# Reordering the first tile of a windowed and latent attention kernel on one Trainium2 core

## The chip, the cores and the metric

The kernel runs on one NeuronCore of a Trainium2 chip. The core has five engines that run their own instruction streams and meet at semaphores: TensorE (PE, matrix multiply), VectorE (DVE), ScalarE (ACT), GpSimd (POOL) and SyncE (SP, which here only issues DMAs). Each engine executes its instructions strictly in the order in which they are written. The metric is the device time of one execution in microseconds (us), the median of several runs.

## What is computed

The input x is 4 sequences of 512 tokens of 128 numbers. Cut to what matters here:

```
Q, K, V   = x @ wq, x @ wk, x @ wv            # 16 heads of 8
local     = softmax(Q K' / sqrt(8), window of 32 back) V
GQ        = x @ wgq                           # 8 latent heads of 8
GK, GV    = mean over 8 tokens of x @ wgk, x @ wgv   # 64 latents
rem       = softmax(GQ GK' / sqrt(8), only latents at or before) GV @ r_out_w
out       = sigmoid(gate_l(Q)) * local + sigmoid(gate_r(Q)) * rem
x         = layernorm(x + out @ w_out)
x         = layernorm(x + mean of two experts picked by a hash of x)
```

## The kernel before

The 2048 tokens are 16 tiles of 128 (`T` = 16; a sequence `b` has `KT_` = 4 tiles). One loop over `t`, written out on every engine, works on tile t: its scores, maxima and exponentials (`Pr`), and at the same time on what is left of tiles t-1 to t-3 (turning `Pr`, weighing the values, gates, projection, first layer norm). After that loop come the sorting of tokens by expert and a loop over expert tiles, which the change does not touch.

Each engine's order is the order of the code. There is no scheduler. What one engine hands to another goes over a semaphore.

The scores of a tile lie in two PSUM tiles: `bS[0]` holds local pair 0 (called a, j = 0) at both ends and the latent scores (l, j = 2) between them, `bS[1]` holds local pair 1 (b, j = 1). On PE, `score_latent` (L1042) writes l, `score_rows` (L1017 and the masks, L1024) writes a and b. On DVE, `largest` takes the maximum of each part (L723 for a and b, L728 for l). On PE, `take_off` subtracts it (L1056 for a and b, L1063 for l). On ACT, `exp` makes `Pr` (L589 for a and b, L593 for l). a and l share a bank, so each of these steps on one waits for both.

Projections go through one PSUM bank, `bJ`. `fill(use)` on PE writes it, `take(use)` on ACT copies it out. The table `pj` numbers the uses in order, and `fill` waits until the use before it has been taken (`pj_free`). Around tile 0 the uses of `bJ` are, in this order: V of tile 0 (fill L993; taken by two `Vx` copies at L565 and `gex` at L570), xT of sequence 1 (transposes of x, fill L942, taken at L540), K of sequence 1 (fill L953, taken at L542). The earlier projections of sequence 0 (xT, WT, K, WG, Q, GQ, G) have banks of their own, `early_bank`; G ends with L981 and is taken by ACT as `GKs` (L575) and `GVr` (L576). POOL's `expand_gk` makes from them `GKx` (L437, needed by the latent scores) and `GVx` (L443). DVE makes the expanded keys `Kx` of sequence 0, and `latent_masks(q)` (L684, L686) writes constant parts of `GQT` and `GKx` for a sequence.

On PE an iteration t ends with `fill(K, b+1)` where k = 0, and iteration t+1 begins with `turn(t, 0)` (L1074, `Pr` transposed into `bT`).

Of the kernel before, what the change touches and what calls it, by code (L numbers as in the profile page):

```python
# [18 lines left out]
def bass_windowed_latent_attention_hash_moe(  # L19
# [7 lines left out]
    NL = 64  # L27
    CH = S // NL
# [6 lines left out]
    T = NB * KT_  # L35
# [11 lines left out]
    with ExitStack() as ctx:  # L47
# [6 lines left out]
        def sem(name):  # L54
            return ctx.enter_context(nc.semaphore(name))
# [120 lines left out]
        pj_free = sem("pj_free")  # L176
        kx_done = sem("kx_done")
        gk_done = sem("gk_done")
        gv_done = sem("gv_done")
        xp_done = sem("xp_done")  # L180
        gates_ok = sem("gates_ok")
# [171 lines left out]
        def _(pool):  # L353
# [76 lines left out]
                       slot4[:], 4).then_inc(kx_done, 1)  # L430

            def expand_gk(b):
                pool.wait_ge(pj_free, pj[("G", b)] + 1)
                q = b % 2
                for m in (slice(0, 1), slice(1, KT_)):
                    n = m.stop - m.start
                    nc.gpsimd.tensor_tensor(  # L437
                        GKx[0:LD, q, m, :, :],
                        GKs[0:LD, q, m.start * LB:m.stop * LB].rearrange("p (m l) -> p m l", l=LB).unsqueeze(2).to_broadcast(
                            [LD, n, LH, LB]),  # L440
                        blk16[0:LD, 0:LH].unsqueeze(1).unsqueeze(3).to_broadcast([LD, n, LH, LB]),
                        ALU.mult).then_inc(gk_done, 1)
                nc.gpsimd.tensor_tensor(  # L443
                    GVx[:, q, :, :, 0:2 * HD],
                    GVr[:].rearrange("p (m a c) -> p m a c", m=KT_, a=LP),
                    headmask[:].rearrange("p (a c) -> p a c", a=LP).unsqueeze(1).to_broadcast([P, KT_, LP, 2 * HD]),
                    ALU.mult).then_inc(gv_done, 1)
# [81 lines left out]
        def _(act):  # L529
# [3 lines left out]
            def take(use):  # L533

                kind, n = use
                act.wait_ge(pj_ready, pj[use] + 1)
                q = n % 2
                src = early_bank.get(use, bJ)
                if kind == "xT":
                    i = nc.scalar.copy(xT[:, q, W:], src[:])  # L540
                elif kind == "K":
                    i = nc.scalar.copy(KT[:, q, :], src[:])  # L542
                elif kind == "WT":
                    i = nc.scalar.copy(wqT[:], src[:, 0:P])
                elif kind == "WG":
                    i = nc.scalar.copy(wvg[:, :, 2 * W:VG], src[:, 0:2 * H].unsqueeze(1).to_broadcast([P, 2, 2 * H]))
                elif kind == "Q":
                    i = nc.scalar.copy(QT[:, q, :], src[:])
                elif kind == "GQ":
                    i = nc.scalar.copy(GQT[0:LD, q, :], src[0:LD, :])  # L550
                elif kind == "B":
                    i = nc.scalar.copy(b1c[:], bJ[:, 0:E * FC])
                elif kind == "R":
                    if n >= 1:
                        act.wait_ge(placed, n)
                    m = (len(chunks[n]) + 1) * E
                    i = nc.scalar.copy(ranks[:].rearrange("p k e -> p (k e)")[:, 0:m], bJ[:, 0:m])
                elif kind == "V":
                    if n >= 2:
                        act.wait_ge(pv_done, 3 * (n - 1))  # L560
                    for c in range(2):
                        h = slice(64 * c, 64 * c + 64)
                        e = 2 * W + (1 - c) * 2 * H
                        at = (1 - c) * VG
                        nc.scalar.copy(Vx[h, q, :, :, c * HD:(c + 1) * HD],  # L565
                                       bJ[h, at:at + BLK * e].rearrange("p (n e) -> p n e", e=e)[:, :, 0:2 * W].rearrange(
                                           "p n (a d) -> p n a d", d=HD))
                    if n >= 2:
                        act.wait_ge(gates_ok, n - 1)
                    i = nc.scalar.activation(gex[:, q, :], bJ[:, GO:GO + 2 * H], ACT.Exp, scale=-1.0)  # L570
                else:
                    if n >= 1:
                        act.wait_ge(gk_done, 2 * n)
                        act.wait_ge(gv_done, n)
                    nc.scalar.mul(GKs[:, q, :], src[:, 0:NL], 1.0 / CH)  # L575
                    i = nc.scalar.copy(GVr[:], src[:, NL:NL + KT_ * LD])  # L576
                i.then_inc(pj_free, 1)

# [32 lines left out]
            for t in range(T + 3):  # L611
                if t >= 3:
                    act.wait_ge(attT_up, t - 2)
                    nc.scalar.copy(attT[:], aT).then_inc(attT_out, 1)
                for j in range(2):
                    if 1 <= t <= T:
                        turned_copy(t - 1, j)
                if t < T:
                    take(("V", t))
                if 2 <= t < T + 2:  # L620
                    act.wait_ge(remT_up, t - 1)
                    nc.scalar.copy(remT[:], rT).then_inc(remT_out, 1)
                if 1 <= t <= T:
                    turned_copy(t - 1, 2)
                if t < T:
                    exp(t, 0)
                for use in behind_latent(t):
                    take(use)
                if t < T:
                    exp(t, 2)  # L630
                    exp(t, 1)
                for use in behind_remote(t) + behind_weighing(t):
                    take(use)
# [20 lines left out]
        def _(dve):  # L654
# [179 lines left out]
            dve.wait_ge(heads_ok, 1)  # L834
            for o in (slice(0, P), slice(P, S)):
                expand(nc.vector, Kx[:, 0, :, W + o.start:W + o.stop], KT[:, 0, o], slot4[:], 4).then_inc(kx_done, 1)
            latent_masks(1)
            for t in range(T + 3):
                b, k = divmod(t, KT_)
                if 2 <= t < T + 2:  # L840
                    normalise(t - 2)
                if t < T:
                    largest(t, 2)
                    largest(t, 0)
                if t >= 3:
                    residual(t - 3)
                if t < T:
                    largest(t, 1)
                    if k == 1 and b + 1 < NB:
                        pooled(b + 1)  # L850
                    gates(t)
                if 2 <= t < T + 2:
                    gate(t - 2)
                if k == 3 and 1 <= b < NB:
                    mark_rounded(b - 1)
                    mark_truncated(b - 1)
                if (k == 0 and 2 <= b < NB) or t == T - 1:
                    mark_group(b - 2 if t < T - 1 else NB - 2)
                if (k == 1 and 2 <= b < NB) or t == T:
                    place(b - 2)  # L860
                if t == T + 1:
                    mark(NB - 1)
# [56 lines left out]
        def _(pe):  # L919
# [77 lines left out]
            def score_rows(t):  # L997
# [14 lines left out]
                for i in range(BLK):  # L1012
                    o = k * P + i * W
                    for g in range(BLK):
                        j, z = divmod(g, 2)
                        opens = j == 1 or (z == 1 and k < 2)
                        mm(bS[j][i * W:(i + 1) * W, z * 768:z * 768 + 256],  # L1017
                           QT[g * W:(g + 1) * W, q, o:o + W], Kx[g * W:(g + 1) * W, q, :, o:o + 2 * W],
                           start=opens, stop=False, skip_group_check=True)
# [10 lines left out]
            def score_latent(t):  # L1030
# [9 lines left out]
                for m in range(0, k + 1, 2):  # L1040
                    n = min(2, k + 1 - m)
                    last = mm(bS[0][:, 256 + m * P:256 + (m + n) * P], GQT[:, b % 2, k * P:(k + 1) * P],  # L1042
                              GKx[:, b % 2, m:m + n, :, :].rearrange("p m h l -> p (m h l)"),
                              start=True, stop=False, skip_group_check=True)
                last.then_inc(scores[2], 1)

            def take_off(t, j):

                if t == 0 and j == 2:
                    pe.wait_ge(minus_ok, 1)  # L1050
                pe.wait_ge(maxed[j], t + 1)
                if j != 1:
# [53 lines left out]
            for t in range(T + 3):  # L1106

                if 1 <= t <= T:
                    turn(t - 1, 0)
                if t == 0:  # L1110
                    pe.wait_ge(wv_ok, 2)
                    pe.wait_ge(pj_free, pj[("WG", 0)] + 1)
                    fill(("V", 0))
                if t < T:
                    score_latent(t)
                if t >= 3:
                    pe.wait_ge(gated, t - 2)
                    nc.tensor.transpose(aT, att[:], ident[:]).then_inc(attT_up, 1)
                if t < T:
                    score_rows(t)  # L1120
                if t >= 3:
                    pe.wait_ge(attT_out, t - 2)
# [17 lines left out]
                    take_off(t, 0)  # L1140
                for use in behind_latent(t):
                    fill(use)
                if t < T:
                    take_off(t, 1)
                if 2 <= t < T + 2:
                    if t == 2:
# [72 lines left out]
```

## Time and profile before

| what | value |
|---|---|
| median of 3 runs | 253.03 us (252.87 to 253.67) |
| the profiled execution's own time | 251.15 us |
| its span | 249.4 us |
| PE busy | 209.9 us, 84% of the span |
| DVE, ACT, POOL busy | 154.7, 116.9, 120.8 us |
| chain that ended last: PE, DMA, issue, DVE | 50%, 20%, 11%, 8% |

The profiled execution is one run. Its span begins with the first instruction and ends with the last; 1.75 us lie around it. All times below are us from the span's start. The attention loop takes the first 135 us or so, the expert loop the stretch from 155 us on. Tile 0 and its projections lie in the first 17 us.

### The profile page before, as it was taken

How to read it: one execution, taken by the hardware profiler on the slowest of the kernel's cores; microseconds unless marked ns; L12 is line 12 of the kernel's file. 1: busy time of each engine (PE TensorE's matmuls, PEld its weight loads, DVE VectorE, ACT ScalarE, POOL GpSimd, SP SyncE). 2: the span in 40 equal slices, each digit the busy share in tenths (PEclk: the TensorE clock that was granted, in tenths of full speed). 3: DMA queues.
4: the chain of work that ended last, by engine and by line, in shares of the span. 5: the costliest groups of instructions: out<-in, count | busy, mean ns of one | idle time of the engine just before them, and what ended most of it. 6: DMA issues, size and time to landing. Idle time of an engine off the chain costs nothing.

```text
span 249.4 us, 10125 instructions
## 1 busy us (share of the span) xinstructions
PE 209.9 (84%) x3630; PEld 181.3 (73%) x3630; DVE 154.7 (62%) x535; ACT 116.9 (47%) x342; POOL 120.8 (48%) x218
## 2 busy tenths in 40 slices
PE   6979999999998899999976200999999999999930
PEld 6646878769876586787864100999999999999930
DVE  7636467768788576887685840265665656556640
ACT  3546637676765564556662000254354355345310
POOL 6451044645532345554446673145465566556551
PEclk9999999999999999999998555799999999999995
DMA  3130120321232303300000011112112112112100
GB/s 97 53 110 24 46 91 3 84 63 58 60 88 87 85 6 97 100 13 15 13 13 15 21 54 43 32 43 56 53 53 53 47 52 59 39 33 58 33 21 7
DMA packets 17894, 12.32 MB, mean 49 GB/s; under 512 B 2639, under 2 KB 16179, under 8 KB 17856
## 3 DMA queue, kind: packets, MB, share of 16 engines
q1 hardware_dynamic: 16288, 9.55, 14.6%
q0 software_dynamic: 1280, 2.11, 2.4%
q8 instruction: 26, 0.43, 0.7%
q10 hardware_dynamic: 288, 0.13, 0.2%
q14 instruction: 12, 0.10, 0.1%
HBM read 9.15 MB, written 3.16 MB: 49 GB/s over the span
## 4 chain that ended last, share of the span: by engine, by line
PE 50%; DMA 20%; issue 11%; DVE 8%; POOL 3%; POOLq 3%; ACT 2%; SPq 0%; DVEq 0%; ACTq 0%
DMA out<-yo,idx 18%; PE bT L1074 7%; PE bV L1089 4%; PE bS L1017 4%; PE bS L1042 4%; PE bJ L993 3%; PE bS L1056 2%; PE bV L1096 2%; PE bS L1024 2%; PE bS L1174 2%; PE bL L1149 2%; PE bL L1123 2%; POOL idx L520 2%; PE bL L1135 2%; PE bV L1183 1%
## 5 line engine op out<-in xcount | busy, mean ns | idle before, releaser
L645 ACT ACTIVATE ha<-bS,b1c 128x128 f32<-128x128 f32 x88 | 25.1, 368 | 56.8 <-PE bS L1174 42.1
L602 ACT COPY PTs<-bT 128x512 f32<-128x512 f32 (+3 forms) x48 | 25.8, 538 | 20.5 <-PE bT L1074 20.4
L504 POOL DMA_INDIRECT out<-yo,idx x22 | 24.9, 1132 | 20.1 <-POOL idx L520 17.2
L452 POOL TENSOR_SCALAR rstd<-mv 128x1 f32<-128x1 f32 x16 | 3.8, 235 | 51.8 <-DVE mv L768 51.8
L1074 PE MATMUL bT<-ident,Pr 128*128 128x128 f32 x168 | 26.6, 275 | 1.2 <-issue 1.1
L1174 PE MATMUL bS<-xsT,w_s 128*128 128x128 f32 x176 | 24.5, 284 | 0.5 <-DVE xsT L883 0.5
L1074 PEld LDWEIGHTS bT<-ident,Pr 128*128 128x128 f32 x168 | 19.7, 143 | 5.2 <-issue 4.7
L1190 PE MATMUL bV<-w_s,hb 128*128 128x128 f32 x176 | 23.3, 275 | 0.0
L1183 PE MATMUL bV<-w_s,ha 128*128 128x128 f32 x176 | 23.2, 275 | 0.0
L1174 PEld LDWEIGHTS bS<-xsT,w_s 128*128 128x128 f32 x176 | 22.2, 198 | 0.9 <-issue 0.8
L900 DVE TENSOR_SCALAR hb<-bT,b1c 128x128 f32<-128x128 f32 x44 | 13.4, 347 | 14.7 <-issue 9.2
L723 DVE TENSOR_REDUCE mx<-bS 128x8 bf16<-128x512 f32 x32 | 21.4, 677 | 0.0
L1183 PEld LDWEIGHTS bV<-w_s,ha 128*128 128x128 f32 x176 | 21.4, 192 | 0.0
L1190 PEld LDWEIGHTS bV<-w_s,hb 128*128 128x128 f32 x176 | 21.4, 192 | 0.0
L589 ACT ACTIVATE Pr<-bS 128x512 f32<-128x512 f32 x32 | 20.0, 624 | 2.6 <-PE bS L1056 2.6
L728 DVE TENSOR_REDUCE mx<-bS 128x8 bf16<-128x128 f32 (+3 forms) x16 | 7.8, 490 | 18.7 <-issue 13.1
L468 POOL DMA_INDIRECT groups<-x,pos x16 | 16.8, 1048 | 3.8 <-issue 3.3
L1089 PE MATMUL bV<-Vx,PTs 128*32 128x18 f32 x1024 | 15.2, 186 | 2.0 <-DVE rem L744 1.3
L1089 PEld LDWEIGHTS bV<-Vx,PTs 128*32 128x32 f32 x1024 | 12.5, 111 | 5.2 <-issue 3.8
L1165 PE MATMUL bS<-ident,xs 128*128 128x128 f32 x23 | 6.5, 284 | 10.8 <-DMA xs<-groups 10.8
L883 DVE COPY xsT<-bS 128x128 f32<-128x128 f32 x23 | 6.7, 291 | 13.6 <-PE bS L1165 13.6
L565 ACT COPY Vx<-bJ 64x256 f32<-64x256 f32 x32 | 12.0, 374 | 6.6 <-PE bJ L993 6.4
(192 smaller groups left out, 494.6 us busy)
## 6 DMA issues: line engine op xcount, KB each, us to landing
w_s<-in_L_ffn_W SPq DMA_DIRECT2D x16, 256.0 KB
xs<-groups SPq DMA_DIRECT2D x23, 64.5 KB
xk<-groups SPq DMA_DIRECT2D x22, 64.5 KB
x_tok<-in_L_attn_x SPq DMA_DIRECT2D x4, 256.0 KB, 3.2
groups<-padrows SPq DMA_DIRECT2D x1, 516.0 KB, 5.3
b2r<-in_L_ffn_b SPq DMA_DIRECT2D x1, 512.0 KB, 3.6
out<-yo,idx POOLq DMA_INDIRECT x22, 2.4
groups<-x,pos POOLq DMA_INDIRECT x16
```

The source lines that it names most:

```text
L468: nc.gpsimd.indirect_dma_start(seg, bass.IndirectOffsetOnAxis(ap=pos[:, t:t + 1], axis=0), x1[:, t, :], None).then_inc(scattered, 16)
L504: nc.gpsimd.indirect_dma_start(out.rearrange("b s d -> (b s) d"), bass.IndirectOffsetOnAxis(ap=idx[:], axis=0), rows, None, bounds_check=T ...
L589: nc.scalar.activation(Pr[:, t % 2, j, :].rearrange("p (z c) -> p z c", z=2), own[j], ACT.Exp, scale=SCALE).then_inc(exped[j], 1)
L602: nc.scalar.copy(PTs[:, j, 0:m, :], bT[:, 0:m * P].rearrange("p (c q) -> p c q", c=m)).then_inc(turned_out, 1)
L645: nc.scalar.activation(ha[:, c, :], bA[:, c * P:(c + 1) * P], ACT.Relu, bias=b1c[:, e * FC + c:e * FC + c + 1]).then_inc(relu_a, 1)
L723: nc.vector.tensor_reduce(mx[:, j, :].rearrange("p (z h) -> p z h", z=2), own[j].rearrange("p z (h k) -> p z h k", h=4), AX.X, ALU.max).th ...
L900: nc.vector.tensor_scalar(hb[:, c, :], bC[:, c * P:(c + 1) * P], b1c[:, a * FC + c:a * FC + c + 1], 0.0, ALU.add, ALU.max).then_inc(relu_b, 1)
L1074: last = nc.tensor.transpose(bT[:, c * P:(c + 1) * P], Pr[:, t % 2, j, c * P:(c + 1) * P], ident[:])
L1089: last = mm(bV[i * W:(i + 1) * W, a * PW:(a + 1) * PW], PTs[:, j, c, i * W:(i + 1) * W], Vx[:, q, i, a, :], start=True, stop=True)
L1174: last = mm(bA[:, c * P:(c + 1) * P], w1_s[:, e, c * P:(c + 1) * P], xsT[:], start=True, stop=True)
L1183: mm(bY[:, 0:D], ha[:, c, :], w2_s[:, e, c, :], start=(c == 0), stop=False)
L1190: last = mm(bY[:, 0:D], hb[:, c, :], w2_s[:, a, c, :], start=False, stop=(c == FC - 1))
```

## The change

In tile 0, and only there, the order is another:

- PE: `score_rows` before `score_latent`, then `take_off` of b, then the fill of V, then `take_off` of l and a, then xT of sequence 1. Since the rows come first, they open the bank (`start=True`) and the latent scores do not.
- DVE: the maximum of b first, then l, then a. `latent_masks(1)` goes from before tile 0 to the beginning of tile 1.
- ACT: the exponentials of b, a, l in this order, and after all of them the take of V, which stood ahead of them; then the take of xT of sequence 1 as before.

In every sequence POOL's `expand_gk` waits for a new semaphore `gks_ok`, raised by the copy `GKs`, for its `GKx` part, and for `pj_free` (raised by `GVr`, the copy after it) only for its `GVx` part.

```diff
@@ expand_gk (POOL)
-                pool.wait_ge(pj_free, pj[("G", b)] + 1)
+                pool.wait_ge(gks_ok, b + 1)
...
+                pool.wait_ge(pj_free, pj[("G", b)] + 1)
                 nc.gpsimd.tensor_tensor(
                     GVx[:, q, :, :, 0:2 * HD],
@@ take (ACT)
-                    nc.scalar.mul(GKs[:, q, :], src[:, 0:NL], 1.0 / CH)
+                    nc.scalar.mul(GKs[:, q, :], src[:, 0:NL], 1.0 / CH).then_inc(gks_ok, 1)
@@ loop over t (ACT)
-                if t < T:
+                if 1 <= t < T:
                     take(("V", t))
...
-                if t < T:
+                if t == 0:
+                    for j in (1, 0, 2):
+                        exp(t, j)
+                    take(("V", t))
+                elif t < T:
                     exp(t, 0)
                 for use in behind_latent(t):
                     take(use)
-                if t < T:
+                if 1 <= t < T:
                     exp(t, 2)
                     exp(t, 1)
@@ loop over t (DVE)
-            latent_masks(1)
             for t in range(T + 3):
+                if t == 1:
+                    latent_masks(1)
...
+                if t == 0:
+                    largest(t, 1)
                 if t < T:
                     largest(t, 2)
                     largest(t, 0)
@@ score_rows, score_latent, take_off (PE)
-                        opens = j == 1 or (z == 1 and k < 2)
+                        opens = j == 1 or t == 0 or (z == 1 and k < 2)
-                              start=True, stop=False, skip_group_check=True)
+                              start=t > 0, stop=False, skip_group_check=True)
-                if t == 0 and j == 2:
+                if t == 0 and j == 1:
                     pe.wait_ge(minus_ok, 1)
@@ loop over t (PE)
                 if t == 0:
+                    score_rows(t)
+                if t < T:
+                    score_latent(t)
+                if t == 0:
+                    take_off(t, 1)
                     pe.wait_ge(wv_ok, 2)
                     pe.wait_ge(pj_free, pj[("WG", 0)] + 1)
                     fill(("V", 0))
-                if t < T:
-                    score_latent(t)
...
-                if t < T:
+                if 1 <= t < T:
                     score_rows(t)
...
-                if t < T:
+                if 1 <= t < T:
                     take_off(t, 1)
```

PE before, from the last piece of V's fill in tile 0 to the first turn (lines as in the profile; out<-in are the tiles):

```order
L993 MATMUL bJ<-wvg,xT 32x96 x2
L1042 MATMUL bS<-GKx,GQT 128x128
L1017 MATMUL bS<-Kx,QT 32x256 x16
L1024 MATMUL bS<-neg,ident 32x256 x16
L1063 MATMUL bS<-mx,minus 128x128
L1056 MATMUL bS<-mx,minus 128x256 x2
L942 MATMUL bJ<-ident,x_tok 128x128 x4
L1056 MATMUL bS<-mx,minus 128x256 x2
L953 MATMUL bJ<-xT,wk_s 128x512
L1074 MATMUL bT<-ident,Pr 128x128 x4
```

PE after, the same stretch; the changed file is ten lines longer here, so L1027, L1034, L1052, L1066, L1073, L1003 and L1084 are L1017, L1024, L1042, L1056, L1063, L993 and L1074 of before, and the first two fills of `bJ` behind V are L952 and L963:

```order
L1027 MATMUL bS<-Kx,QT 32x256 x16
L1034 MATMUL bS<-neg,ident 32x256 x16
L1052 MATMUL bS<-GKx,GQT 128x128
L1066 MATMUL bS<-mx,minus 128x256 x2
L1003 MATMUL bJ<-wvg,xT 32x64 x4
L1003 MATMUL bJ<-wvg,xT 32x96 x2
L1003 MATMUL bJ<-wvg,xT 32x64 x8
L1003 MATMUL bJ<-wvg,xT 32x96 x2
L1073 MATMUL bS<-mx,minus 128x128
L1066 MATMUL bS<-mx,minus 128x256 x2
L952 MATMUL bJ<-ident,x_tok 128x128 x4
L963 MATMUL bJ<-xT,wk_s 128x512
```

The fill of V went from the front of the scores to a place between two subtractions, right ahead of the two other fills of `bJ`.

ACT before, from the end of the early projections to the take of K:

```order
L576 COPY GVr<-bL 128x256
L565 COPY Vx<-bJ 64x32x8 x2
L570 ACTIVATE gex<-bJ 128x32
L589 ACTIVATE Pr<-bS 128x512
L540 COPY xT<-bJ 128x512
L593 ACTIVATE Pr<-bS 128x128
L589 ACTIVATE Pr<-bS 128x512
L542 COPY KT<-bJ 128x512
```

ACT after, the same stretch (two lines further down in the file):

```order
L578 COPY GVr<-bL 128x256
L591 ACTIVATE Pr<-bS 128x512 x2
L595 ACTIVATE Pr<-bS 128x128
L567 COPY Vx<-bJ 64x32x8 x2
L572 ACTIVATE gex<-bJ 128x32
L542 COPY xT<-bJ 128x512
L544 COPY KT<-bJ 128x512
```

The three instructions that empty `bJ` of V moved behind all three exponentials, and the copy of xT stands directly behind them.

## Rows read from the trace of the kernel before

**Rows 1.** Chain that ended last: start us, us, engine, tile, line.

```profile
13.28 0.69 DVE mx L723
14.10 0.22 PE bS L1063
14.32 0.30 PE bS L1056 x2
15.77 1.12 PE bJ L953 x2
16.90 0.44 PE bT L1074 x4
```

**Rows 2.** PE in order of time: start us, us, line, operation, [idle before <-releaser].

```profile
10.33 0.71 PE L993 MATMUL bJ<-wvg,xT 128*32 128x64 f32 x32
11.53 0.49 PE L1042 MATMUL bS<-GKx,GQT 128*128 128x128 f32 x2 [0.48 <-POOL GKx L437]
11.94 0.71 PE L1017 MATMUL bS<-Kx,QT 32*32 32x256 f32 x32
12.40 0.58 PE L1024 MATMUL bS<-neg,ident 32*32 32x256 bf16 x16
14.45 0.60 PE L942 MATMUL bJ<-ident,x_tok 128*128 128x128 f32 x4
16.73 0.60 PE L1074 MATMUL bT<-ident,Pr 128*128 128x128 f32 x4
```

**Rows 3.** ACT in order of time, from the take of G to the exponentials.

```profile
10.44 0.22 ACT L575 ACTIVATE GKs<-bL 128x64 f32<-128x64 f32 x1 [0.48 <-PE bL L981]
10.56 0.37 ACT L576 COPY GVr<-bL 128x256 f32<-128x256 f32 x1
11.11 0.76 ACT L565 COPY Vx<-bJ 64x256 f32<-64x256 f32 x2 [0.18 <-PE bJ L993]
11.88 0.20 ACT L570 ACTIVATE gex<-bJ 128x32 f32<-128x32 f32 x1
14.64 0.60 ACT L589 ACTIVATE Pr<-bS 128x512 f32<-128x512 f32 x1 [2.57 <-PE bS L1056]
15.14 0.58 ACT L540 COPY xT<-bJ 128x512 f32<-128x512 f32 x1
15.60 0.30 ACT L593 ACTIVATE Pr<-bS 128x128 f32<-128x128 f32 x1
15.77 0.62 ACT L589 ACTIVATE Pr<-bS 128x512 f32<-128x512 f32 x1
```

**Rows 4.** DVE in order of time: a mask copy, maxima of tile 0 and tile 1.

```profile
10.45 0.42 DVE L684 COPY GQT<-ident 64x512 f32<-64x512 f32 x1
...
13.07 0.29 DVE L728 TENSOR_REDUCE mx<-bS 128x8 bf16<-128x128 f32 x1 [1.85 <-PE bS L1024]
...
18.81 0.42 DVE L728 TENSOR_REDUCE mx<-bS 128x8 bf16<-128x256 f32 x1 [3.65 <-PE bS L1024]
19.15 1.28 DVE L723 TENSOR_REDUCE mx<-bS 128x8 bf16<-128x512 f32 x2
```

**Rows 5.** POOL in order of time: the expansions of GK and of K.

```profile
11.08 1.19 POOL L437 TENSOR_TENSOR GKx<-GKs,blk 64x128 f32<-64x128 f32 x2 [2.99 <-ACT GVr L576]
...
17.67 2.04 POOL L283 TENSOR_TENSOR Kx<-KT,slot 128x512 f32<-128x512 f32 x2 [2.54 <-ACT KT L542]
```

**Rows 6.** Stretches of 2 us: length, busy us (instructions) of PE, PEld, DVE, ACT, POOL, PEclk, DMA share, GB/s.

```profile
14.00:16.00 2.00, 1.39 (x10) 1.08 (x11) 1.09 (x3) 1.36 (x4) 0.86 (x6) 1.00 0.43 134
134.00:136.00 2.00, 1.14 (x5) 0.72 (x5) 1.16 (x6) 0.27 (x1) 0.56 (x2) 0.74 0.10 33
156.00:158.00 2.00, 2.00 (x10) 2.00 (x10) 0.00 (x0) 0.18 (x1) 0.98 (x1) 0.50 0.35 66
160.00:162.00 2.00, 2.00 (x21) 2.00 (x20) 1.15 (x5) 0.00 (x0) 0.00 (x0) 1.00 0.19 33
```

**Rows 7.** PE in order of time, the first wait of tile 1.

```profile
21.30 1.13 PE L957 MATMUL bJ<-xT,wq_s 128*128 128x512 f32 x2 [0.22 <-ACT gex L570]
```

More of the change, by code:

```diff
@@ L178, in bass_windowed_latent_attention_hash_moe @@
         gk_done = sem("gk_done")
+        gks_ok = sem("gks_ok")
         gv_done = sem("gv_done")
@@ L847, in _ @@
                 if t < T:
-                    largest(t, 1)
+                    if t >= 1:
+                        largest(t, 1)
                     if k == 1 and b + 1 < NB:
```

## The prediction

> **What bounds the kernel now.** I read the chain that ended last first, for the stretch that the change touches [rows 1]. There it goes from the maximum of a on DVE (13.28) to the subtractions on PE (14.10 and 14.32), over ACT, to the fill of K of sequence 1 (15.77) and to the first turn (16.90). From there on it stays almost wholly on PE: in tile 1 the first wait that a row names is 0.22 us at 21.30 [rows 7]. So what the change is worth is one number: by how much the first turn, which opens tile 1 on PE, comes sooner or later. All that stands behind it moves along with it. Then I read each engine in order of time for the lengths and gaps [rows 2 to 5], and last the granted clock [rows 6].
>
> The reader should see two waits. PE stands still from 12.98 (12.40 + 0.58) [rows 2] to 14.10 [rows 1], while DVE takes maxima. And ACT idles 2.57 us before its first exponential at 14.64 [rows 3]. In that idle time lies the take of V, done at 12.08 (11.88 + 0.20) [rows 3]. This is why the fill of xT at 14.45 [rows 2] finds `bJ` free and costs nothing: it lies beside the exponential.
>
> **Scores, earlier.** V's fill began at 10.33 [rows 2], right behind G. Now `score_rows` begins there: Q and the keys are ready. From its first matmul to the end of the masks it takes 1.04 us (11.94 to 12.98) [rows 2], so it ends at 11.37. The latent scores come behind it. The masks begin 0.46 after the rows and issue some 0.5 long, so the latent scores start near 11.30. They need `GKx`, and POOL now starts on `GKs`: the old start of 11.08 stood 0.15 behind `GVr` (10.56 + 0.37 = 10.93) [rows 3, 5], the new one stands 0.15 behind `GKs` (10.66), at 10.81. The gain on POOL is 0.27. Half of its 1.19 for two, taken as an upper bound for the smaller first piece, ends at 11.41, so the latent scores start between 11.30 and 11.45 and end by 11.94 (0.49 long) [rows 2].
>
> **Maxima.** The first maximum began 0.09 behind the last mask (12.98 to 13.07) [rows 2, 4]. The one of b therefore starts at 11.46 and ends at 12.15 (0.69) [rows 1]. l (0.29, the next starts 0.21 after it) and a follow at 12.06 and 12.27, the spacing of a pair of large ones being 0.60 (1.28 - 0.68) [rows 1, 4]. a ends at 12.96. It ended at 13.97 before, so 1.01 is won. DVE is free for this, because the two mask copies (10.45, 0.42 each, 0.76 together) went to tile 1. There they lie in the 3.65 us that DVE idled before the maximum at 18.81 [rows 4], so I cost them at nothing; without that cover they cost 0.76. POOL works beside these maxima now. The pair at 19.15 took 1.28 while POOL expanded K until 19.71 [rows 4, 5], the same pace as the lone one [rows 1], so I add nothing.
>
> **V's fill on PE.** The subtraction of b starts 0.13 behind its maximum, as 13.97 to 14.10 did [rows 1], at 12.28. V's fill follows near 12.5 and lasts 0.71 [rows 2], until 13.2. The subtraction of l can start at 13.09 (12.96 + 0.13). Matmuls overlap (rows to masks 0.46 for a group that lasts 0.71 [rows 2]), so V's fill is just about covered by the wait for a. Bounds: nothing, or 0.12 if its full length holds up l. I take nothing. l and a then need 0.52 (14.10 to 14.62) [rows 1] and end at 13.61, against 14.62: **1.01 us sooner**.
>
> **V's take, behind the exponentials.** This is what is lost. ACT starts the exponential of a at 13.64. b's was done before. The next instruction follows 0.50 later (14.64 to 15.14), and one behind l 0.17 later (15.60 to 15.77) [rows 3]. So the first `Vx` copy starts at 14.31. Two copies and `gex` take 0.97 (11.11 to 12.08) [rows 3], so `bJ` is free at 15.28. Only then may PE fill xT: 15.33, 0.60 long [rows 2], ready at 15.93. ACT copies it in 0.58 [rows 3], until 16.54, and the fill of K starts 0.05 later, as 15.72 to 15.77 did [rows 1, 3], at 16.59 instead of 15.77. On PE the first turn is queued behind the fill of K: with the same distance as before (15.77 to 16.73 [rows 1, 2]) it starts at 17.55 instead of 16.73. **Sum: +0.82 us.** Said otherwise: from the end of the subtraction of a to the fill of K it took 1.15 us, because xT lay beside the exponential, and now takes 2.98, because l, V's take and xT's fill and copy stand in one row. 1.01 is won and 1.83 is spent.
>
> Queued behind PE's wait for `bJ` are the fills of xT and K and then all of tile 1, though `Pr` of tile 0 is ready by then. The ends of this sum: +0.6 if ACT and PE overlap more than the starts show, +1.0 if V's fill holds up l and each hand-over costs a little more.
>
> **The rest.** SP's next load of x waits for the exponential of b of tile 0, which comes some 3 us sooner; nobody waits for that load until sequence 2, so nothing. In the sequences 1 to 3 POOL starts `GKx` 0.27 sooner, as above; the latent scores that need it come a tile later, so nothing, and at best 0.27 three times.
>
> **Against its own time.** The profiled execution took 251.15 us (span 249.4 and 1.75 around it), 1.88 below the median of 253.03. +0.82 gives 251.97 there and 253.85 against the median.
>
> **The rivals.** The first is the granted clock. PE's row for 14 to 16 us shows 1.00, the 2.4 GHz level, with PE busy 1.39 of 2 us. It shows 0.74 for 134 to 136, where the clock fell to the 1.2 GHz level while PE still was busy for 1.14 of 2 us, with waits between short matmuls [rows 6]. After the change PE has, between 13.6 and 16.6, only the 0.60 us of xT's fill. That is emptier than the stretch in which the clock fell, but short, and the wait of 1.12 us before 14.10 did no harm. The price is read at either level: 10 matmuls in 2 us at 0.50, 21 at 1.00 [rows 6]. At the low level PE stayed busy without a break from before 156 until past 158 before the clock came back. So tile 1 would run some 2 to 3.4 us at half pace and lose 1.0 to 1.7 us: 254.9 to 255.6. It decides if the clock falls before tile 1's dense work begins. The Trainium skill (TensorE: Matmul & The Clock Gate, What's actually happening) says that the throttled clock is the default and that activity releases it; by this rule the longer gaps speak against the change and give the rival's 255.2, by the row of 14 to 16 us the sum stays. The trace agrees with the rule at 134 to 136, and no run here shows it in tile 0.
>
> The second ends on the other side: faster. The chain of before reads subtraction, exponential, xT, K, turn, and each step up to the exponential comes 1.01 sooner. If V's take were out of the way, K's fill would start at 14.76 and the time would be 252.0. Its place is the wait of xT's fill for `bJ`, its price -1.01, and it decides if xT's fill starts before 14.3. For it speaks ACT's idle time until 13.64. Against it speak ACT's order and the number of V's use in `pj`, which leave V's take no place ahead of the exponentials.
>
> The third is no change: the 0.82 is given back later, because PE waits for others in tiles 1 to 15 (0.22 at 21.30 [rows 7] is one), and POOL's three earlier starts help DVE. It would give 253.0 to 253.4. Against it: those waits hang on PE's own fills and move along.
>
> **How the numbers follow.** About 0.3% (0.76 us) is what a measurement of this kernel can tell from no change. The forecast, 253.6 to 254.05, has a chance of 0.46 and lies across that limit, a little more above (0.27) than below (0.19). The clock has 0.33, no change 0.14, faster 0.07. Slower by over 0.3% is 0.27 + 0.33 = 0.60, within 0.3% is 0.19 + 0.14 = 0.33, faster 0.07. The range goes from 253.1 to 255.6: it leaves out the faster case and the ends of the second and fourth. The predicted time is that of the likeliest case, 253.85.
>
> **What would show it.** The maximum of b starts near 11.5 and that of a ends near 13.0 (scores earlier). V's fill lies between two subtractions, and l's starts near 13.1. xT's fill starts near 15.3 with a wait for ACT's `gex` of about 1.5 us. The first turn starts near 17.5, and from there every tile lies 0.8 later than before. PEclk is 1.00 for 14 to 22 us, or not, and then the first rival holds. An xT fill before 14.5, or a shift that fades between tile 1 and the expert loop, would make the forecast wrong.

## The result and the profile after

The changed kernel takes 255.37 us (median of 4 runs, 254.27 to 256.54) against 252.95 us (251.38 to 253.67): the ratio is 1.0102, with a 95% interval from 1.0054 to 1.015. It is slower by 2.4 us. In more rounds (below) the ratio was 1.014 (1.0083 to 1.0198). The ratios leave out runs more than 1.5% above the fastest of the same kernel, the medians do not. The time lies in the forecast's range. But it is not the likeliest case, 253.85: it is the first rival's, in which the granted clock falls.

The profiled execution of after took 254.27 us, with a span of 252.5. PE in order of time, the stretch of [rows 2] (start us, us, line, operation, [idle before <-releaser]):

```profile
9.50 1.06 PE L991 MATMUL bL<-wgv_s,xph 128*128 128x64 f32 x8
10.48 0.71 PE L1027 MATMUL bS<-Kx,QT 32*32 32x256 f32 x32
12.42 0.38 PE L1066 MATMUL bS<-mx,minus 128*128 128x256 bf16 x2 [0.48 <-DVE mx L729]
12.73 0.71 PE L1003 MATMUL bJ<-wvg,xT 128*32 128x64 f32 x32
13.37 0.23 PE L1073 MATMUL bS<-mx,minus 128*128 128x128 bf16 x1
13.44 0.38 PE L1066 MATMUL bS<-mx,minus 128*128 128x256 bf16 x2
15.52 0.89 PE L952 MATMUL bJ<-ident,x_tok 128*128 128x128 f32 x4 [1.70 <-ACT gex L572]
17.09 2.08 PE L963 MATMUL bJ<-xT,wk_s 128*128 128x512 f32 x2 [0.67 <-ACT xT L542]
18.95 1.06 PE L1084 MATMUL bT<-ident,Pr 128*128 128x128 f32 x4
```

The reader should see two things. Between the last subtraction (13.44) and xT's fill (15.52) PE waits 1.70 us for `gex`, the last instruction of V's take. And from xT's fill on the same instructions last longer than before: 0.89 for 0.60 and 1.06 for 0.60 [rows 2], and K's fill 2.08 for 1.12 [rows 1]. The stretches of 2 us say why (PE's busy time is the second number; PEclk, the granted clock, is the third from the end, 1.00 being the 2.4 GHz level and 0.50 the 1.2 GHz level; compare [rows 6]):

```profile
12.00:14.00 2.00, 1.40 (x37) 0.83 (x37) 1.07 (x3) 0.74 (x2) 1.79 (x8) 1.00 0.04 8
14.00:16.00 2.00, 0.48 (x4) 0.48 (x4) 0.46 (x2) 1.45 (x5) 0.74 (x5) 0.95 0.51 143
16.00:18.00 2.00, 1.33 (x3) 0.51 (x3) 0.83 (x3) 0.58 (x1) 0.00 (x0) 0.50 0.76 179
18.00:20.00 2.00, 2.00 (x7) 1.28 (x6) 0.00 (x0) 0.59 (x1) 0.07 (x1) 0.50 0.27 73
20.00:22.00 2.00, 2.00 (x50) 0.78 (x49) 0.00 (x0) 0.58 (x1) 1.97 (x2) 0.50 0.01 4
22.00:24.00 2.00, 2.00 (x107) 1.61 (x105) 1.54 (x3) 0.58 (x1) 0.00 (x0) 0.84 0.00 0
```

In 14 to 16 PE is busy for 0.48 of 2 us, where it was busy for 1.39 before [rows 6], and near the end of that stretch the clock goes from the 2.4 GHz level to the 1.2 GHz level. It stays there until between 22 and 24. ACT shows the row of copies that PE waits for; compare [rows 3], where V's copies stand ahead of the exponentials and xT's copy between them:

```profile
13.86 0.60 ACT L591 ACTIVATE Pr<-bS 128x512 f32<-128x512 f32 x1 [0.42 <-PE bS L1066]
14.35 0.27 ACT L595 ACTIVATE Pr<-bS 128x128 f32<-128x128 f32 x1
14.51 0.75 ACT L567 COPY Vx<-bJ 64x256 f32<-64x256 f32 x2
15.27 0.20 ACT L572 ACTIVATE gex<-bJ 128x32 f32<-128x32 f32 x1
16.45 0.58 ACT L542 COPY xT<-bJ 128x512 f32<-128x512 f32 x1 [0.98 <-PE bJ L952]
```

The start of tile 2 shows what tiles 0 and 1 lose. PE before, in order of time, G and the local scores of tile 2:

```profile
9.35 1.06 PE L981 MATMUL bL<-wgv_s,xph 128*128 128x64 f32 x8
25.25 0.71 PE L1017 MATMUL bS<-Kx,QT 32*32 32x256 f32 x32
```

PE after, the same scores:

```profile
29.03 0.71 PE L1027 MATMUL bS<-Kx,QT 32*32 32x256 f32 x32
```

The scores begin 3.78 later. G had begun and ended 0.15 later already (9.50 against 9.35), so 3.6 us come from tiles 0 and 1. These are two single executions, of 251.15 and 254.27 us; the medians lie 2.4 us apart.

### The profile page after: what moved, and what is told of

It reads as the page before. It is cut to its first block, busy times and chain, and to the rows that moved or that the text cites. A ratio compares the mean times of both kernels' runs of the same rounds, so it can differ in the third digit from the quotient of the medians.

```text
span 252.5 us, 10126 instructions
## 1 busy us (share of the span) xinstructions
PE 212.5 (84%) x3630; PEld 182.7 (72%) x3630; DVE 153.7 (61%) x535; ACT 116.8 (46%) x342; POOL 120.6 (48%) x218
## 4 chain that ended last, share of the span: by engine, by line
PE 73%; DMA 7%; issue 6%; DVE 4%; POOL 3%; ACT 3%; POOLq 2%; SPq 0%; ACTq 0%; DVEq 0%
PE bT L1084 7%; PE bS L1187 7%; PE bV L1196 6%; PE bV L1203 6%; DMA out<-yo,idx 6%; PE bV L1099 4%; PE bS L1027 4%; PE bS L1052 4%; PE bJ L1003 3%; PE bT L1191 3%; PE bS L1191 3%; PE bV L1106 3%; PE bS L1066 2%; PE bS L1034 2%; PE bL L1136 2%
## 5 line engine op out<-in xcount | busy, mean ns | idle before, releaser
L1084 PE MATMUL bT<-ident,Pr 128*128 128x128 f32 x168 | 27.1, 279 | 0.1
L1084 PEld LDWEIGHTS bT<-ident,Pr 128*128 128x128 f32 x168 | 20.3, 146 | 5.3 <-issue 5.1
L284 POOL TENSOR_TENSOR Kx<-KT,slot 128x512 f32<-128x512 f32 x12 | 12.4, 1036 | 4.9 <-ACT KT L544 4.9
```

Source lines behind the costliest of these rows:

```text
L1084: last = nc.tensor.transpose(bT[:, c * P:(c + 1) * P], Pr[:, t % 2, j, c * P:(c + 1) * P], ident[:])
```

## The experiments

Two theories stood against each other. Theory 1: the queue behind V's take costs the 0.8 us of the prediction's sum, and the empty time that it leaves on PE brings the clock down, which costs the rest. Theory 2: the wait costs it all, whatever the clock. A third, that another part of the change costs time, was asked along the way. Single executions of one kernel lie up to 5.6 us apart here (the kernel before: 250.24 to 255.85 in 35 runs), so medians of many runs are compared, each with the kernel before on the same chip.

**The gap filled.** On the changed kernel:

```diff
                     take_off(t, 0)
+                if t == 0:
+                    pe.wait_ge(pj_free, pj[("GQ", 0)] + 1)
+                    for _ in range(12):
+                        nc.tensor.transpose(bV[:, 0:P], ident[:], ident[:])
```

> The changed kernel, with twelve 128x128 transposes of the identity that nobody reads, put on PE into the 1.70 us in which it waits for the take of V, into a bank that is free there. They should last some 1.3 to 1.4 us (four warm ones took 0.60) and so end before the bank is free; no other instruction moves. Theory 1 (the granted clock): the shift of the first turn is +0.8 us and the rest of the loss, some 1.6 us, comes from the two slow stretches that the empty time in tile 0 brings about. With the gap filled the clock stays at 1.00 in tile 0 and 1, the first turn starts 0.8 to 1.0 later than before, and the time is 0.7 to 1.1 us over the kernel before. Theory 2 (the wait for V's take and what it drags along, whatever the clock): the time stays 2.0 us or more over the kernel before, as in the changed kernel.

Measured: 253.13 us against 252.67, ratio 1.0035 (0.9992 to 1.0077). PE in order of time:

```profile
9.27 1.06 PE L991 MATMUL bL<-wgv_s,xph 128*128 128x64 f32 x8
13.20 0.38 PE L1066 MATMUL bS<-mx,minus 128*128 128x256 bf16 x2
13.43 1.47 PE L1157 MATMUL bV<-ident 128*128 128x128 f32 x12
15.29 0.66 PE L952 MATMUL bJ<-ident,x_tok 128*128 128x128 f32 x4 [0.39 <-ACT gex L572]
16.62 1.12 PE L963 MATMUL bJ<-xT,wk_s 128*128 128x512 f32 x2 [0.68 <-ACT xT L542]
17.58 0.60 PE L1084 MATMUL bT<-ident,Pr 128*128 128x128 f32 x4
```

The stretches of 2 us of the same kernel:

```profile
14.00:16.00 2.00, 1.55 (x13) 1.07 (x11) 0.67 (x3) 1.23 (x6) 0.59 (x4) 1.00 0.60 179
16.00:18.00 2.00, 1.38 (x6) 0.86 (x7) 0.63 (x2) 0.79 (x2) 0.00 (x0) 1.00 1.05 214
```

xT's fill still waits for `gex`, and the order of the work is that of the changed kernel. But in this execution the clock holds at 1.00, and the first turn starts at 17.58, 0.85 later than in [rows 2]. G ended 0.08 sooner here than before, so the queue cost 0.93, against 0.82 in the sum. The kernel is 0.5 us over the kernel before by the medians and 0.9 by the ratio, where theory 1 gave 0.7 to 1.1 and theory 2 gave 2.0 or more. Most of the loss of the changed kernel is gone with twelve matmuls that nobody reads. This is theory 1; theory 2 falls.

The filler does not seem to hold the clock in every execution. Each execution has its mean granted clock on record. In the profiles in which the clock fell in tile 0 or 1 this mean is 0.923 to 0.931, in the others 0.937 to 0.948. The profile above is of the fastest of the twelve executions (251.03 us, 0.948). Seven of the twelve lie at 0.930 or lower, and three of these took 255.7 to 256.4 us. Where they lost the clock is not shown, since none of them was profiled.

**The changed kernel again**, unedited.

> The changed kernel once more, in more rounds, beside the kernels of this group on one chip. Theory 1 (the granted clock): the clock falls in tile 0 or 1 in most executions, for one or two slow stretches, so the median is 1.8 to 2.8 us over the kernel before and hardly any execution is as fast as the fast ones of before; the profile shows a slow stretch between 14 and 24 us, or where it shows none, that execution is only some 0.8 us over before. If the slow stretch of the first profile was chance, the median is 0.6 to 1.0 us over.

Measured: 255.65 us against 252.58, ratio 1.014 (1.0083 to 1.0198). By the medians that is 3.1 us over, a little more than the 1.8 to 2.8 of theory 1. None of its runs is under 254.2, while before reaches 250.3. In all ten executions of the changed kernel on record the mean granted clock is 0.931 or lower. The slow stretch was not chance: in this profile it is there again, shorter (stretches of 2 us):

```profile
14.00:16.00 2.00, 0.48 (x4) 0.42 (x4) 0.47 (x2) 1.44 (x5) 0.73 (x5) 1.00 0.49 152
16.00:18.00 2.00, 1.32 (x4) 0.63 (x3) 0.83 (x3) 0.58 (x1) 0.00 (x0) 0.63 1.13 209
18.00:20.00 2.00, 2.00 (x8) 1.29 (x6) 0.00 (x0) 0.77 (x2) 0.30 (x1) 0.51 0.18 35
20.00:22.00 2.00, 2.00 (x72) 1.19 (x74) 0.60 (x2) 0.45 (x2) 1.73 (x2) 1.00 0.01 4
```

PE in order of time, tile 2's local scores in the same profile:

```profile
27.84 0.71 PE L1027 MATMUL bS<-Kx,QT 32*32 32x256 f32 x32
```

They begin 2.59 later than before. Less the 0.14 by which G ended later and the 0.93 that the queue cost with the gap filled, the clock cost 1.5 us in this execution and, by the same reckoning, 2.7 us in the first.

**The same filler in the kernel before**, as a control: eight transposes behind tile 0's masks, where PE waits 1.12 us for the first maxima.

```diff
                     score_rows(t)
+                if t == 0:
+                    pe.wait_ge(pj_free, pj[("GQ", 0)] + 1)
+                    for _ in range(8):
+                        nc.tensor.transpose(bV[:, 0:P], ident[:], ident[:])
```

> The kernel before with eight transposes of the identity that nobody reads, in the 1.12 us in which PE waits for the first maxima; the control to the filler in the changed kernel. Theory 1: in the kernel before the clock mostly stays up in tile 0, so filling the gap changes the median by less than 0.5 us either way; if the slow executions of before (up to 255.9) were those in which the clock fell here too, the median falls by 0.5 to 1.0 us and the slow ones go. A theory by which matmuls that nobody reads make the kernel faster in any place says 1 us or more under before.

Measured: 251.03 us (249.94 to 252.64) against 252.58 (250.31 to 255.63), ratio 0.9956 (0.9918 to 0.9993). The first turn does not move (16.65 here, 16.73 in [rows 2]). PE in order of time:

```profile
12.82 1.09 PE L1124 MATMUL bV<-ident 128*128 128x128 f32 x8
14.02 0.22 PE L1063 MATMUL bS<-mx,minus 128*128 128x128 bf16 x1
15.69 1.12 PE L953 MATMUL bJ<-xT,wk_s 128*128 128x512 f32 x2 [0.51 <-ACT xT L540]
16.65 0.60 PE L1074 MATMUL bT<-ident,Pr 128*128 128x128 f32 x4
```

The median fell by 1.55 us, more than the "less than 0.5" that theory 1 gave for a clock that mostly stays up, and the times over 252.7 went, which is its other branch. The mean granted clock is 0.932 or lower in 9 of the 23 executions of the kernel before beside it, and in none of the twelve here (0.935 to 0.942). So the kernel before seems to lose the clock in tile 0 in some of its executions. That is inferred from the spread and from these means: its one profile shows 1.00 throughout tile 0, and no profile was taken of an execution of it that shows the fall. By its size the gain also fits the theory that matmuls without a use help in any place; against it stands that the fastest execution hardly changed (249.94 against 250.31). No run has them in a place without a gap.

**V first again.** The changed kernel with V's fill and take back ahead of the scores.

```diff
                 if t == 0:
+                    pe.wait_ge(wv_ok, 2)
+                    pe.wait_ge(pj_free, pj[("WG", 0)] + 1)
+                    fill(("V", 0))
                     score_rows(t)
...
                     take_off(t, 1)
-                    pe.wait_ge(wv_ok, 2)
-                    pe.wait_ge(pj_free, pj[("WG", 0)] + 1)
-                    fill(("V", 0))
...
+                    take(("V", t))
                     for j in (1, 0, 2):
                         exp(t, j)
-                    take(("V", t))
```

> The changed kernel with one part undone: V's fill on PE and its take on ACT stand again ahead of the scores and the exponentials, as before the change. The order of the scores and maxima (local first, pair b first), gks_ok and the moved mask copies stay. V's fill delays the rows by about 0.5 us against the changed kernel, so the subtraction of a ends some 0.4 to 0.5 us sooner than before the change, but xT's fill finds its bank free. ACT order: b, a, l, xT. Theory 1 and theory 2 both say that K's fill starts 0.2 to 0.5 us sooner than before, that the clock stays at 1.00 through tile 1, and that the time is 0.2 to 0.5 us under the kernel before. A third theory, that the reordered scores or the moved masks are what costs time, says that it stays slower than before by 1 us or more.

Measured: 252.93 us against 252.67, ratio 0.9997 (0.9953 to 1.0041). K's fill starts at 15.69, 0.08 sooner than before, though G ended 0.15 later. In the profiled execution the clock is not lost. PE in order of time:

```profile
14.20 0.60 PE L952 MATMUL bJ<-ident,x_tok 128*128 128x128 f32 x4
15.69 1.12 PE L963 MATMUL bJ<-xT,wk_s 128*128 128x512 f32 x2 [0.90 <-ACT xT L542]
```

Its stretch of 14 to 16 us:

```profile
14.00:16.00 2.00, 1.10 (x8) 0.84 (x8) 0.94 (x3) 1.31 (x4) 0.98 (x5) 1.00 0.48 150
```

The forecast gain of 0.2 to 0.5 us cannot be told from none; seven of its twelve executions have a mean granted clock of 0.932 or lower. But the third theory, which asked for 1 us or more, falls for the reordered scores and the moved masks: with V in its old place they cost nothing that can be told. The loss hangs on where V stands.

**One wait less.** The changed kernel with a bank of its own for xT of sequence 1.

```diff
-... ("G", 0): bL}
+... ("G", 0): bL, ("xT", 1): bV}
...
+                elif use == ("xT", 1):
+                    pe.wait_ge(pj_free, pj[("GQ", 0)] + 1)
...
```

> The changed kernel with one wait taken away: xT of sequence 1 gets a PSUM bank of its own (that of GQ, which has been emptied long before), so its fill need not wait for the take of V. ACT's order stays: b, a, l, V, xT. xT's fill comes right behind the subtractions, near 13.8, but its copy still stands behind V's take on ACT, near 15.5, and K's fill near 16.1. Theory 2: the wait for the bank is worth its 1.70 us less what ACT still holds, so the first turn comes some 0.6 sooner than in the changed kernel, and the time is 0 to 0.4 us over the kernel before. Theory 1: the gap on PE now lies between xT's and K's fill and is nearly as long (some 1.7 us), so the clock can still fall in some runs: between 0.1 and 2.0 us over the kernel before, with a slow stretch in the profile where it is much.

Measured: 252.72 us against 252.67, ratio 1.0005 (0.9963 to 1.0047). xT's fill no longer waits, K's does. PE in order of time:

```profile
13.66 0.60 PE L954 MATMUL bV<-ident,x_tok 128*128 128x128 f32 x4
16.00 1.82 PE L965 MATMUL bJ<-xT,wk_s 128*128 128x512 f32 x2 [1.74 <-ACT xT L542]
```

Its stretches of 2 us:

```profile
14.00:16.00 2.00, 0.26 (x3) 0.02 (x1) 0.46 (x2) 1.92 (x6) 0.74 (x5) 1.00 0.51 143
16.00:18.00 2.00, 2.00 (x4) 0.91 (x5) 0.84 (x3) 0.14 (x1) 0.00 (x0) 0.57 0.77 191
```

K's fill starts 0.23 later than before, 0.15 of it because G ended later. The profiled execution, with 254.17 one of the longer ones, lost the clock too: the gap has only moved behind xT's fill. By the median most executions lose less than those of the changed kernel. Both theories allowed that, so this run tells little between them.

**POOL's earlier start alone**, on the kernel before: `expand_gk` waits for `gks_ok` for its `GKx` part, as in the change's diff, nothing else.

> The kernel before with one part of the change alone: POOL's expansion of GK waits for the copy of GK and not for the copy of GV behind it, in every sequence. The latent scores of tile 0 come 0.27 us sooner; so do the rows behind them, up to the first turn. All theories: 0.2 to 0.3 us under the kernel before, which is within what can be told from no change; the clock at 1.00 through tile 1. If this part were what costs time, it would be 1 us or more over.

Measured: 252.15 us against 252.58, ratio 0.9999 (0.9961 to 1.0038). Its latent scores start at 11.17, with a wait of 0.22 us for `GKx` instead of 0.48, and the first turn comes 0.36 sooner than in [rows 2], of which 0.1 is an earlier G. It costs nothing that can be told, and the gain is too small to be told.

**The queue taken apart.** On the changed kernel xT of sequence 1 is filled while PE waits for the maximum of b, into the bank of GQ, and taken ahead of the exponentials. K of sequence 1 gets the bank of G and follows the last subtraction. The table `pj` and the waits of the two fills change along with it.

```diff
+... ("xT", 1): bV, ("K", 1): bL}
...
                 if t == 0:
+                    fill(("xT", 1))
                     take_off(t, 1)
...
                 if t == 0:
+                    take(("xT", 1))
                     for j in (1, 0, 2):
                         exp(t, j)
                     take(("V", t))
...
```

> The changed kernel with the three fills in another order: xT of sequence 1 is filled on PE in the 0.5 us in which it waits for the maximum of b, into the bank of GQ; ACT takes it in its idle time ahead of the exponential of b; K of sequence 1 gets the bank of G and its fill follows the subtraction of a at once. V keeps its place. Nothing on the way to the first turn waits for V's take any more. K's fill should start near 13.7 and the first turn near 14.7, 2.0 us sooner than before. Both theories: 1.5 to 2.2 us under the kernel before if tile 1 moves along with its first turn; with the clock at 1.00 in tile 1. If ACT, which now copies K behind V, holds up the turns of tile 0, 1.0 to 1.5 us.

Measured: 250.37 us against 252.67, ratio 0.994 (0.99 to 0.9981): 2.3 us by the medians, 1.5 by the ratio. The first turn starts at 14.28, 2.45 sooner than before, but a part is lost again in tile 1. DVE, POOL and PE in order of time:

```profile
15.86 1.32 DVE L691 COPY GQT<-ident 64x512 f32<-64x512 f32 x1
17.09 1.26 DVE L693 COPY GKx<-neg 64x512 f32<-64x512 f32 x1
...
15.85 2.22 POOL L284 TENSOR_TENSOR Kx<-KT,slot 128x512 f32<-128x512 f32 x2 [1.08 <-ACT KT L544]
...
19.56 0.27 PE L1078 MATMUL bS<-mx,minus 128*128 128x256 bf16 x1 [1.12 <-DVE mx L730]
```

The mask copies that the change had moved to tile 1 take 1.32 and 1.26 instead of 0.42 each [rows 4], since POOL expands K at the same time, and PE waits 1.12 us for the maxima behind them.

**The masks moved once more.** In the kernel with the queue taken apart they go into DVE's wait for `gex` in tile 0.

```diff
-                if t == 1:
-                    latent_masks(1)
...
                     if t >= 1:
                         largest(t, 1)
+                    else:
+                        latent_masks(1)
```

> The kernel with xT ahead (the three fills in another order), and the mask copies for sequence 1 on DVE moved from tile 1 to tile 0, behind the last maximum and ahead of the gates, where DVE waits 2.4 us for gex. In the kernel with xT ahead they took 2.58 us instead of 0.76, beside POOL's expansion of K, and PE waited 1.12 us for the maximum behind them. With that gone tile 2 should start 2.2 to 2.4 us sooner than before instead of 1.5, and the time should be 0.5 to 1.1 us under that of the kernel with xT ahead, 2.0 to 3.0 us under the kernel before. If the wait only moves to another place, it stays as it is.

Measured: 249.58 us against 252.58, ratio 0.9893 (0.9839 to 0.9946). This beats both kernels: the masks take 0.42 and 0.51, about their old time, and tile 1 keeps what tile 0 wins. DVE and PE in order of time:

```profile
13.00 0.42 DVE L691 COPY GQT<-ident 64x512 f32<-64x512 f32 x1
13.34 0.51 DVE L693 COPY GKx<-neg 64x512 f32<-64x512 f32 x1
...
13.56 1.02 PE L968 MATMUL bL<-xT,wk_s 128*128 128x512 f32 x2
14.41 0.65 PE L1089 MATMUL bT<-ident,Pr 128*128 128x128 f32 x4
...
18.38 0.27 PE L1078 MATMUL bS<-mx,minus 128*128 128x256 bf16 x1
```

The slowest of its 6 runs (250.22) is under the fastest of the kernel before beside it (250.31). PE has hardly a gap left in tile 0 (busy 1.95 of 2 us in 12 to 14), and in the profile the clock is 1.00 in every stretch there.

## Why the prediction was right and where it was not

*Scores and maxima, earlier.* Right. With the 0.15 by which G ended later, the rows were due at 10.48 and started there. The maxima of b and a started at 11.58 and 12.39 (due 11.61 and 12.42), and `GKx` on POOL at 10.96, as due. DVE and POOL of after in order of time, against [rows 4, 5]:

```profile
11.58 0.69 DVE L729 TENSOR_REDUCE mx<-bS 128x8 bf16<-128x512 f32 x1 [1.01 <-PE bS L1034]
12.19 0.28 DVE L734 TENSOR_REDUCE mx<-bS 128x8 bf16<-128x128 f32 x1
12.39 0.68 DVE L729 TENSOR_REDUCE mx<-bS 128x8 bf16<-128x512 f32 x1
...
10.96 1.19 POOL L438 TENSOR_TENSOR GKx<-GKs,blk 64x128 f32<-64x128 f32 x2 [2.74 <-ACT GKs L577]
```

*V's fill.* I took nothing, with a bound of 0.12. It held up the subtraction of l by about that: 13.37, due 13.24. The bound was the value, but at ACT's exponential of a only 0.07 of it was left (13.86, due 13.79).

*V's take and the queue behind it.* Right, step by step: `Vx` at 14.51 (due 14.46), xT's fill at 15.52 (due 15.48). The sum of +0.82 is about what remains when the clock holds: 0.93 against G with the gap filled. Of the 0.11 more, 0.04 had gathered when xT's fill began, and 0.07 come from that fill (0.66 for 0.60) and the hand-over to its copy. Where I said that from the end of the subtraction of a to the fill of K it "now takes 2.98", the filled kernel takes 3.04 (13.58 to 16.62).

*The masks.* They cost nothing in this kernel, as said: DVE did them in its idle time (16.10 and 16.44, 0.42 each). "Without that cover they cost 0.76" was too low. When tile 1 came sooner they met POOL's expansion and cost PE 1.12 us.

*The choice among the cases.* This failed. The range held because it took in the rival's times, and not because the likeliest case was right. I gave the clock 0.33 and the held clock 0.46. The step that failed is "emptier than the stretch in which the clock fell, but short, and the wait of 1.12 us before 14.10 did no harm". Both halves were weak. In both profiles of this kernel the clock fell at the end of a stretch in which PE was busy 0.48 of 2 us, or right behind it, although no single wait in it is longer than 1.70 us. And the control suggests that the wait of 1.12 us does harm the kernel before in some executions. One profiled execution at 1.00 showed that the clock can hold there, not that it does.

*The rival's price.* 1.0 to 1.7 us came from a slow stretch of 2 to 3.4 us. The 3.4 is in none of the prediction's rows; in the trace of before PE's dense work starts at 155.72, and the first line at full pace (L1183) at 159.08, 3.36 later. The price fits the second execution (1.5). The first had a slow stretch of some 7 us and lost 2.7. In the profile with twelve idle transposes in the gap the stretch 16 to 18 shows 1.00, without them 0.50 and 0.63. This agrees with the rule of the Trainium skill (TensorE: Matmul & The Clock Gate, What's actually happening) that activity releases the throttle, now in tile 0.

*The other rivals.* The loss is not given back in the medians. In the traces the shift against the one profile of before changes by -0.9 to +0.4 us between tile 2 and the end of the attention loop, in the kernels with the change and in those without it, so no fading can be read from it. In after 3.78 becomes 3.11 (L980 at 134.97, L970 before at 131.86); with V first it changes by as much, by 0.67. The faster case needed V's take out of the way. With xT ahead of it and the two banks the kernel is faster, as that rival's place said. But this goes further than the rival: K's fill then also need not wait for a copy of xT beside the exponential. So the 2.45 at the first turn is not its price, and no run measures the 1.01.

*What can be told.* I took 0.3% as what a measurement tells from no change. The interval of the result is 0.5% to either side, so the whole of the likeliest case, 0.6 to 1.0 us, could hardly have been told from none.

## What to carry to other kernels

A shared bank ties its users into one chain: when a user moves later, follow every later use of the same bank before counting what came sooner. A gap on PE has two prices, its length and what it does to the clock of the dense work behind it; the second can be the larger one (1.5 and 2.7 us here against 0.9), and a few matmuls that nobody reads test for it. Where single executions spread by 2%, one clean profile does not show that a gap is harmless.

## What the runs showed of the hardware that was not expected

Matmuls without a use made a kernel faster: eight transposes in the kernel before brought the median from 252.58 (23 runs) to 251.03 us (12 runs) and the spread from 5.3 to 2.7 us. In the changed kernel the clock fell in tile 0 though the waits of PE before it were only 0.48 and 1.70 us.

Two copies on DVE from SBUF to SBUF went from 0.42 to 1.32 and 1.26 us beside a POOL operation on SBUF, while the maxima, which read PSUM, kept their pace beside the same operation [rows 4, 5]. The Trainium skill (SBUF — State Buffer, Who interferes with whom) describes one pair of ports that DVE and GpSimd lock against each other for a whole instruction; these rows agree: each copy lasts 0.8 to 0.9 us longer, beside two POOL instructions that take 2.22 us together.
